# A software-pipelined turn of the edge visits, with transposes in place of identity matmuls

### What is the reference?

```python
xl = (x @ Wl).reshape(n, H, D)              # n = 1250, H = 4, D = 64
xr = (x @ Wr).reshape(n, H, D)
msg = xl[src] + xr[dst]
act = jnp.where(msg > 0, msg, NEG_SLOPE * msg)
e = jnp.einsum('ehd,hd->eh', act, att)
m = jax.ops.segment_max(e, dst, num_segments=n)
p = jnp.exp(e - m[dst])
denom = jax.ops.segment_sum(p, dst, num_segments=n)
alpha = p / (denom[dst] + 1e-16)
out = jax.ops.segment_sum(alpha[..., None] * xl[src], dst, num_segments=n)
x = x + out.reshape(n, HID) @ W_up
x = x + ffn(layernorm(x))                   # dense MLP and 2,048 experts
```

### What does the change do?

The loop body is rotated. TensorE begins a body with the scores of visit `at` and the exponents of visit `before`; then the four rounds of score rows of `at` are interleaved with the destinations and sources of the next visit, `after`; then come that visit's linear part and the sums of `before`. ScalarE's relus move to the next visit likewise. VectorE now runs the exponents and the weighing of `before`, the one-hots of the visit two on (`then`), the first masking, the edges' hots, the second masking, the maxima of `at`, the mask of `after`, and the sums of `before`. The sources' matmuls against the identity become transposes. A score row's matmul contracts 32 partitions instead of 128, the rows come in another order (two heads of one pair of tiles), and the exponents use another PSUM bank. The release of the gather buffers goes by the weighing's own semaphore, and some small tiles get more buffers. The prologue and epilogue are rewritten to match (left out here, as is the rest that only passes one more argument on). Indentation is cut.

```diff
-oh_d = [carve(CH, BF16) for _ in range(2)]
+oh_d = [carve(CH, BF16) for _ in range(U)]
-e_row = carve(WJ)
+e_row = [carve(WJ) for _ in range(2)]
-dcol_c = [carve(T) for _ in range(2)]
+dcol_c = [carve(T) for _ in range(U)]
-m_s = carve(HEADS)
+m_s = [carve(HEADS) for _ in range(2)]
...
-g_free = [sem("g_free_a"), sem("g_free_b")]
...
 later = eng.value_load(n_turns[0:1, 1:2], min_val=NT // U - 1, max_val=MAXV // U - 1)
 def turn(i, n):
     at = [Visit(u, U * i + u, i) for u in range(U)]
     at += [Visit(u, U * i + U + u, i + 1) for u in range(n)]
+    at += [None] * (2 if n == 0 else 0)
     for u in range(U if n else U - 1):
-        both(at[u + 1], at[u], at[u + 2] if u + 2 < len(at) else None)
+        both(at[u + 1], at[u], at[u + 2], at[u + 3])
     return at[U - 1]
-front(Visit(0, 0, 0), Visit(1, 1, 0))
+front(Visit(0, 0, 0), Visit(1, 1, 0), Visit(2, 2, 0))
 with eng.Fori(0, later) as i:
-    turn(i, 2)
+    turn(i, 3)
 last(turn(later, 0))
...
     for b in range(2):
         if b == 0:
             pool.wait_ge(idx_in[u], 16 * n + 16)
-        pool.wait_ge(g_free[b], v + 1)
+        pool.wait_ge(wg_ready[b], v + 1)
         pace = pool.tensor_tensor(pace_pool[:, 2 * u + b:2 * u + b + 1], zero_pool[:], zero_pool[:], ALU.add)
         if b == 1:
...
     if b == 1:
         act.sem_inc(idx_free, 1)
-def act_scores(v):
+def act_scores(par, v):
     act.wait_ge(e_ps, v + 1)
     act.activation(e_row_b, ps[:, 4, 0:WJ], ACT.Copy)
-    act.activation(e_row, ps[:, 4, 0:WJ], ACT.Copy).then_inc(e_copied, 1)
+    act.activation(e_row[par], ps[:, 4, 0:WJ], ACT.Copy).then_inc(e_copied, 1)
+def act_rows(v):
     act.wait_ge(fold_done, v + 1)
     for k in range(2 * HEADS):
+        i, j = k // NJ, k % NJ
+        rows = score_r[:, j // 2, :].rearrange("p (h f n) -> p h f n", h=HEADS, f=2)[:, 2 * i:2 * i + 2, j % 2, :]
         act.wait_ge(bc_ps, 8 * v + k + 1)
-        act.activation(score_r[:, k // HEADS, (k % HEADS) * HT * P:(k % HEADS + 1) * HT * P], banks(ROW_BANK[k % 3]), ACT.Copy)\
+        act.activation(rows, banks(ROW_BANK[k % 3]).rearrange("p (h n) -> p h n", h=2), ACT.Copy)\
             .then_inc(bc_copied, 1)
-def act_factor(v):
+def act_factor(par, v):
     act.wait_ge(m_ready, v + 1)
-    act.activation(m_s, m_d, ACT.Exp).then_inc(ms_ready, 1)
+    act.activation(m_s[par], m_d, ACT.Exp).then_inc(ms_ready, 1)
 def act_weights(v):
     act.wait_ge(z_ready, v + 1)
     act.activation(wgt.rearrange("p t (h s) -> p (t h) s", s=SLOT)[:, :, HD], z_e, ACT.Exp).then_inc(p_ready, 1)
...
-def act_both(at, before, after):
-    act_relu(at.v, 0)
-    act_factor(before.v)
-    act_relu(at.v, 1)
+def act_both(at, before, after, then):
+    act_scores(at.par, at.v)
+    act_factor(before.par, before.v)
     act_weights(before.v)
-    act_scores(at.v)
+    act_rows(at.v)
+    if after is not None:
+        act_relu(after.v, 0)
+        act_relu(after.v, 1)
...
 for s in (drow_free, fold_done):
     dve.sem_inc(s, 1)
-for s in (idx_free, *g_free):
+for s in (idx_free, *wg_ready):
     dve.sem_inc(s, U)
 phase(dve, 1)
-def dve_one_hots(at):
+def dve_entry(at):
     at.load_window(dve)
     at.load_chunk(dve)
+def dve_one_hots(at):
     v, w, c, par = at.v, at.w, at.c, at.par
     dve.wait_ge(drow_in, 16 * v + 16)
-    dve.tensor_scalar(oh_d[par], drow, win_node[:, bass.ds(w, 1)], None, ALU.is_equal)
+    dve.tensor_scalar(oh_d[at.u], drow, win_node[:, bass.ds(w, 1)], None, ALU.is_equal)
     dve.tensor_scalar(xr_w[par].rearrange("p s n -> p (s n)"), xr3[:, bass.ds(w, 1), :, :].rearrange("p o s n -> p (o s n)"),
                       1.0, None, ALU.mult).then_inc(ohd_ready, 1)
-    dve.tensor_scalar(dcol_c[par], dcol[:, bass.ds(c, T)], win_base[:, bass.ds(w, 1)], None, ALU.subtract)
+    dve.tensor_scalar(dcol_c[at.u], dcol[:, bass.ds(c, T)], win_base[:, bass.ds(w, 1)], None, ALU.subtract)
     dve.drain()
     dve.sem_inc(drow_free, 1)
...
 def dve_exponents(v):
     dve.wait_ge(z_ps, v + 1)
     dve.tensor_scalar(z_e.rearrange("p (j f h) -> p f j h", j=NJ, f=TJ),
-                      ps[:, 7, SUMS:SUMS + EH].rearrange("p (f j h) -> p f j h", f=TJ, j=NJ), 80.0, None, ALU.min)\
+                      ps[:, ROW_BANK[2], 0:EH].rearrange("p (f j h) -> p f j h", f=TJ, j=NJ), 80.0, None, ALU.min)\
         .then_inc(z_ready, 1)
 def dve_weigh(u, v, b):
...
         dve.wait_ge(p_ready, v + 1)
     dve.tensor_tensor(wv[:, :, :, 0:HD], gath[u][:, h, 0:HID].rearrange("p t (h d) -> p t h d", h=HEADS),
                       wv[:, :, :, HD:SLOT].broadcast_to((P, HT, HEADS, HD)), ALU.mult).then_inc(wg_ready[b], 1)
-    dve.drain()
-    dve.sem_inc(g_free[b], 1)
-def dve_mask(par, v):
-    dve.tensor_scalar(mask, oh_d[par], -1.0, BIG, ALU.add, ALU.mult)
-def dve_mask_rows(v):
-    for b in range(2):
-        dve.wait_ge(bc_copied, 8 * v + HEADS * (b + 1))
-        rows = score_r[:, b, :].rearrange("p (h n) -> p h n", h=HEADS)
-        dve.tensor_tensor(rows, rows, mask[:, b * HT * P:(b + 1) * HT * P].rearrange("p (h n) -> p h n", h=1)
-                          .broadcast_to((P, HEADS, HT * P)), ALU.add)
+def dve_mask(u):
+    dve.tensor_scalar(mask, oh_d[u], -1.0, BIG, ALU.add, ALU.mult)
+def dve_mask_rows(v, i):
+    dve.wait_ge(bc_copied, 8 * v + HEADS * (i + 1))
+    rows = score_r.rearrange("p b (h n) -> p b h n", h=HEADS)[:, :, 2 * i:2 * i + 2, :]
+    dve.tensor_tensor(rows, rows, mask.rearrange("p (b h n) -> p b h n", b=2, h=1)
+                      .broadcast_to((P, 2, 2, HT * P)), ALU.add)
 def dve_sums(at):
     v, w = at.v, at.w
     av = acc_all[:, bass.ds(w, 1), :, :].rearrange("p o h s -> p (o h) s")
     dve.wait_ge(ms_ready, v + 1)
-    dve.tensor_tensor(av, av, m_s.rearrange("p (h o) -> p h o", o=1).broadcast_to((P, HEADS, SLOT)), ALU.mult)
+    dve.tensor_tensor(av, av, m_s[at.par].rearrange("p (h o) -> p h o", o=1).broadcast_to((P, HEADS, SLOT)), ALU.mult)
     dve.drain()
     dve.wait_ge(sc_ps, v + 1)
     dve.tensor_tensor(av, av, ps[:, 7, 0:HEADS * SLOT].rearrange("p (h s) -> p h s", h=HEADS), ALU.add)
     dve.drain()
-def dve_edge_hots(par):
+def dve_edge_hots(at):
     for t in range(T):
-        last = dve.tensor_scalar(oh_e[par][:, t, :], iota_row[:], dcol_c[par][:, t:t + 1], None, ALU.is_equal)
...
-def dve_both(at, before, after):
-    if before.w is None:
-        before.load_window(dve)
-    dve_mask_rows(before.v)
-    dve_maxima(before)
+def dve_both(at, before, after, then):
+    for x in (before, at):
+        if x.w is None:
+            x.load_window(dve)
     dve_exponents(before.v)
+    if then is not None:
+        dve_entry(then)
     dve_weigh(before.u, before.v, 0)
     dve_weigh(before.u, before.v, 1)
-    dve_mask(at.par, at.v)
-    dve_edge_hots(at.par)
+    if then is not None:
+        dve_one_hots(then)
+    dve_mask_rows(at.v, 0)
+    dve_edge_hots(at)
+    dve_mask_rows(at.v, 1)
+    dve_maxima(at)
     if after is not None:
-        dve_one_hots(after)
-    if at.w is None:
-        at.load_window(dve)
+        dve_mask(after.u)
     dve_sums(before)
...
 def rows_of(m, b):
     return m[:, b * HT * P:(b + 1) * HT * P]
-def pe_destinations(par, at):
+def pe_destinations(at, b):
     v = at.v
-    for b in range(2):
-        if b == 0:
-            pe.wait_ge(ohd_ready, v + 1)
-        if not isinstance(v, int):
-            pe.wait_ge(relu_ready[b], v)
-        for k in range(KH):
-            for s in range(3):
-                pe.matmul(banks(2 * b + k),
-                          xr_w[par][:, s, k * P:(k + 1) * P],
-                          rows_of(oh_d[par], b), start=(s == 0), stop=False, skip_group_check=True)
+    if b == 0:
+        pe.wait_ge(ohd_ready, v + 1)
+    if not isinstance(v, int) or v > 0:
+        pe.wait_ge(relu_ready[b], v)
+    for k in range(KH):
+        for s in range(3):
+            pe.matmul(banks(2 * b + k), xr_w[at.par][:, s, k * P:(k + 1) * P], rows_of(oh_d[at.u], b),
+                      start=(s == 0), stop=False, skip_group_check=True)
 def pe_sources(at, b):
     pe.wait_ge(g_in[at.u][b], 16 * HT * at.n + 16 * HT)
     for k in range(KH):
         for t in range(HT):
             last = pe.matmul(ps[:, 2 * b + k, t * P:(t + 1) * P], gath[at.u][:, b * HT + t, k * P:(k + 1) * P], ident[:],
-                             start=False, stop=(t == HT - 1), skip_group_check=True)
+                             start=False, stop=(t == HT - 1), is_transpose=True, skip_group_check=True)
     last.then_inc(msg_ps[b], 1)
 def pe_linear(u, v):
-    if not isinstance(v, int):
+    if not isinstance(v, int) or v > 0:
         pe.wait_ge(bc_copied, 8 * v)
     for f in range(TJ):
         for j in range(NJ):
...
                              start=False, stop=(k == KH - 1), skip_group_check=True)
     last.then_inc(e_ps, 1)
-def pe_score_rows(v, first=0, end=2 * HEADS):
-    for k in range(first, end):
-        b, h = k // HEADS, k % HEADS
-        if k == 0:
+def pe_score_rows(v, first=0, end=HEADS):
+    for n in range(first, end):
+        if n == 0:
```

(150 more changed lines are left out.)

### Where does the old version spend its time?

How to read it: one execution, slowest core, us unless ns; L and a number is a source line. 1 busy time by engine, 2 the same in 40 slices (tenths; PEclk the granted TensorE clock), 3 DMA queues, 4 the chain that set the end, 5 groups by cost and what they waited for, 6 DMA issues and landing times.

```text
span 1820.3 us, 27573 instructions
## 1 busy us (share of the span) xinstructions
PE 1643.6 (90%) x8989; PEld 1162.4 (64%) x9033; DVE 1310.6 (72%) x3739; ACT 440.5 (24%) x760; POOL 466.1 (26%) x466
## 2 busy tenths in 40 slices
PE   3948999999999999997879999998999999999997
PEld 2625666666666666664467877776667676676764
DVE  6655887787787788885637768677777676776864
ACT  0104444444444444441221121111010000000000
POOL 0028666666766666640000000000000000000000
PEclk9979999999999999998899999998999999999999
DMA  5024333333333333322210000132122111101131
GB/s 183 0 77 113 103 104 100 102 101 103 96 92 101 102 99 105 105 72 106 80 47 26 13 26 13 72 112 106 52 93 77 52 55 69 48 30 52 39 108 43
DMA packets 51846, 140.09 MB, mean 77 GB/s; under 512 B 14492, under 2 KB 18076, under 8 KB 51808
## 3 DMA queue, kind: packets, MB, share of 16 engines
q1 hardware_dynamic: 30688, 75.95, 12.3%
q0 software_dynamic: 21120, 63.66, 12.1%
HBM read 127.22 MB, written 12.35 MB: 77 GB/s over the span
## 4 chain that ended last, share of the span: by engine, by line
PE 47%; DVE 2%; PEld 1%; issue 1%; ACT 1%; DVEq 0%; PEldq 0%; DMA 0%; ACTq 0%; SPq 0%
PE ps L1468 14%; PE ps L1450 14%; PE ps L1413 11%; PE ps L1435 3%; PE ps L1385 2%; PE ps L1459 1%; PE ps L1422 1%; DVE arena L1164 1%; DVE arena L1172 1%; PEld ps L1450 1%; PE ps L1394 0%; PEld ps L1435 0%; ACT arena L615 0%; DVE xs L1030 0%; DVE xs L1190 0%
## 5 line engine op out<-in xcount | busy, mean ns | idle before, releaser
L508 POOL DMA_INDIRECT slot<-xl_rows,arena x176 | 205.2, 1166 | 51.1 <-issue 46.8
L1450 PE MATMUL ps<-arena,slot 128*128 (+1 forms) x960 | 212.7, 383 | 2.9 <-ACT arena L666 2.9
L1468 PE MATMUL ps<-slot,arena 128*128 128x512 f32 x480 | 210.1, 596 | 5.6 <-DVE arena L1184 3.2
L508 POOL DMA_INDIRECT arena<-xl_rows,arena x176 | 201.9, 1147 | 49.7 <-issue 45.2
L575 ACT ACTIVATE arena<-ps 128x512 bf16<-128x512 f32 x352 | 181.6, 604 | 126.8 <-PE ps L1316 126.8
L1450 PEld LDWEIGHTS ps<-arena,slot 128*128 128x128 f32 x960 | 183.4, 192 | 28.6 <-issue 3.7
L1334 PE MATMUL ps<-arena 128*128 128x260 f32 x704 | 180.9, 400 | 19.7 <-DVE arena L949 19.7
L1164 DVE SCALAR_TENSOR_TENSOR arena<-arena 128x128 f32<-128x128 f32 x640 | 171.5, 345 | 12.2 <-DMA arena<-comp_rows 8.3
L1334 PEld LDWEIGHTS ps<-arena 128*128 128x128 f32 x704 | 130.7, 195 | 60.2 <-DVE arena L949 41.5
L1468 PEld LDWEIGHTS ps<-slot,arena 128*128 128x128 f32 x480 | 91.7, 191 | 115.4 <-issue 111.3
L1172 DVE SCALAR_TENSOR_TENSOR arena<-arena 128x128 f32<-128x128 f32 x480 | 136.8, 347 | 8.9
(11 more groups left out here) (241 smaller groups left out, 2355.6 us busy)
## 6 DMA issues: line engine op xcount, KB each, us to landing
arena<-comp_rows SPq DMA_DIRECT2D x40, 576.5 KB, 3.7
arena<-in_dst SPq DMA_DIRECT2D x44, 512.0 KB, 4.2
slot<-in_down_t POOLq DMA_DIRECT2D x3, 2048.0 KB, 8.7
slot<-in_up POOLq DMA_DIRECT2D x3, 2048.0 KB, 8.2
comp_rows<-arena SPq DMA_DIRECT2D x10, 576.5 KB, 2.9
xs<-in_x SPq DMA_DIRECT2D x4, 1024.0 KB, 10.6
out<-xs SPq DMA_DIRECT2D x4, 1024.0 KB
arena<-xl_rows,arena POOLq DMA_INDIRECT x176
```

The costliest lines, as they stand in the source:

```text
L508: pool.indirect_dma_start(gath[u][:, t, :], None, xl_dram[:, :], bass.IndirectOffsetOnAxis(ap=idx[u][:, t:t + 1], axis=0)).then_inc(g_in[u ...
L1450: last = pe.matmul(banks(6, 2)[:, j * GT:(j + 1) * GT], dn_s[q][:, k, j * P:(j + 1) * P], hg[:, k, :], start=(k == 0), stop=(k == KD - 1))
L1468: last = pe.matmul(banks(2 + 2 * i + n), v_t[:, b, i * P:(i + 1) * P], up_s[q][:, b, n * 512:(n + 1) * 512], start=(b == 0), stop=(b == EB ...
```

### What were the times without the change?

| | before |
|---|---|
| median of the timed runs | 1817.63 us |
| the profiled execution, its time | 1822.24 us |
| its span in the trace | 1820.3 us |
| mean granted TensorE clock | 0.975 |
| TensorE busy, span | 1643.6 us (90%) |
| VectorE busy, span | 1310.6 us (72%) |
| ScalarE busy, span | 440.5 us (24%) |
| GpSimd busy, span | 466.1 us (26%) |
| TensorE share of the chain that ended last | 47% |

### What happened to the run time?

The edit saved 0.9% of the run time.

The changed kernel takes 1801.4 us in the median of 5 runs (1798.74 to 1802.36), the kernel before 1817.63 us (1812.21 to 1822.73): a ratio of 0.991, with a 95% interval of 0.9882 to 0.9937. It is faster by 16 us; 82 us were forecast.

A forecast was written before the change was run, and what follows sets the result against it. TensorE set the pace of the visits and VectorE was to become the limit: 16.1 us less 14.1 to 14.2 us, about 1.9 us per visit, over 43 overlapped visits 82 us. Predicted 1735 us, range 1700 to 1775.

The forecast's parts named there:

- VectorE becomes the limit: In the visits, VectorE replaces TensorE as pace-setter, once TensorE needs some 12.8 us per visit; VectorE's instructions stay 12.9 us.
- VectorE's cycle is about 14.1 us: Per visit after the change: 12.9 us of instructions, about 0.9 us of pipeline drains, some 0.3 us of round trip left.
- The round trip was said to be filled by the mask and the sums: Between the last maximum's negation and the weighing, the earlier visit's mask and sums fill most of a 1.8 us gap.
- A visit before takes 16.1 us: Steady stretch of the kernel before: 31 visits in 500 us, TensorE busy 14.7 us and VectorE 12.9 us per visit.
- The transposes take 1.9 us off TensorE: Sources' matmuls cost 3.8 us per visit in two records each; a transpose needs one pass, so TensorE loses about 1.9 us.
- TensorE's idle time, which was expected to close: Next visit's destinations and sources between the rounds of score rows should close most of TensorE's 1.4 us idle per visit.
- GpSimd's gathers stay under the new period, and nothing behind the visits changes: GpSimd's gathers, busy 10.6 us per visit, stay below the new visit period; the part after the visits keeps its time.
- The way it might have got slower: Transposes dear as matmuls, VectorE waiting 3.5 us for score rows: visit 16.4 us, kernel 1831 us; slower by over 0.5%: 0.03.

### Why was the prediction wrong?

The forecast was 82 us less, and 16 us were measured. The main cause: VectorE reads the numbers of a visit's window and chunk from SBUF into registers, and the change put these register loads into the round trip from the maxima through TensorE and ScalarE to the weighing, where VectorE had no queued work left to hide them. They cost 49 us. With the loads moved behind the weighing, and nothing else touched, the changed kernel took 1752.34 us instead of 1801.4 us; with two of them per visit moved ahead of the weighing in the kernel before, that kernel rose from 1819.48 us to 1879.27 us.

Point by point:

- **VectorE becomes the limit.** Right. With the transposes taken back alone, TensorE was busy 37 us more in 500 us of visits and the kernel took 1797.64 us; with 12 idle-time matmuls added per visit, 1797.31 us. Neither changed the period of a turn, 61.7 us.
- **VectorE's cycle is about 14.1 us.** This is the step that failed. It added 12.9 us of instructions, 0.9 us of drains and 0.3 us of round trip, and had no term for the register loads, which have no records and count as no busy time. The round trip was said to be filled by the mask and the sums; it was, and the loads then opened it again, by about 0.95 us between exponents and weighing in every visit and by 1.9 and 0.8 us ahead of the exponents in the first two visits of each turn of four. The cycle came out at 15.42 us. With the loads behind the weighing it was 14.17 to 14.25 us, close to the forecast, though in part by luck: VectorE's instructions took 12.5 us a visit there and its idle time was 1.7 us, where 12.9 and 1.2 us had been added, two errors that cancel.
- **A visit before takes 16.1 us.** Too long: it came from 31 folds counted in 500 us, and the stretch holds a fraction of a visit more. Four visits took 63.25 us, 15.81 each. The 0.3 us are worth 43 x 0.3 = 13 of the 82 us forecast, and with the 49 us of the loads they make 62 of the 66 us that were missing. With 15.81 and 15.42 us the sum is 43 x 0.39 = 17 us, against 16 us measured; with 15.81 and 14.17 to 14.25 it is 67 to 71 us, against 67 us measured with the loads behind the weighing.
- **The transposes take 1.9 us off TensorE.** About right in size: the sources went from 3.7 to 2.2 us a visit, 1.5 us less; with the matmuls put back into the changed kernel they took 4.1 us (136.0 us in 32.8 visits), so there the transposes save 1.9 us. They bought no time, because TensorE spent it waiting for VectorE's maxima: its idle time ahead of the exponents' matmuls went from 4.5 us to 52.7 us in 500 us. So TensorE's idle time, which was expected to close, grew from 1.4 us to 2.3 us a visit. With the loads behind the weighing that wait was 42.6 us, 1.2 us a visit; this is less than the transposes save, so they may be worth something there, which was not tried.
- **GpSimd's gathers stay under the new period, and nothing behind the visits changes.** Right: GpSimd was busy 359.6 us of 500, and 391.0 us when the visit was shorter still. From the last maxima to the end of the span the profiled executions took 980.5 us before and 982.4 us after.
- **The way it might have got slower:** transposes as dear as the matmuls, and VectorE waiting 3.5 us a visit for score rows. Neither came: VectorE's idle time ahead of the maskings was 8.3 us in 500 us, 0.3 us a visit.

In these runs a load was cheap or dear by what stood ahead of it. In the kernel before, the loads followed eight edge hots, 1.65 us of work without a drain, and the one-hots started with no gap. Behind the weighing (2.36 us) two loads left no gap, and four left 0.72 us. Behind the drain of the sums, with VectorE empty, one load showed as 0.86 us of idle time and two, with the loop's branch, as 1.96 us. The section Sequencer Loop of the page Perfetto Trace Analysis of the Trainium skill says that a sequencer pushes engine instructions into a queue and executes control instructions itself; it does not say which of them a register load is. The trace agrees with its being one of the latter, with 0.32 us of idle time ahead of the weighing without the loads against 1.30 us with them. The page DMA: Bandwidth & Descriptors of the Trainium skill (Latency and other measured facts) gives a floor of about 600 ns for a `tensor_load`; the page does not say whether it means a load like these, and the 0.86 us of idle time before the exponents in a turn's second visit, which holds one register load and a drain, does not contradict it.

One thing stays open: a turn's first visit is still 1.4 us longer than the others with the loads out of the way. That visit has the loop's branch on every engine and four loads behind one weighing (0.72 us of gap, and 0.53 us ahead of the exponents); the two were not tried apart. In the kernel before, too, the visit with the branch was the longest, 16.46 us against 15.41 to 15.88 us.

### What carries over to other kernels?

When a change moves a block of code, list what the profile does not count (register loads, waits, drains, branches) and ask of each what the engine has queued ahead of it; here two loads behind 2.36 us of weighing left no gap, and the same two in the gap of a round trip held the weighing up by 1 us. Idle time that the profile puts down to a releaser which had ended a microsecond earlier can be such an uncounted instruction. And take the period of a loop from the starts of one instruction over a whole turn, not from a count in a window: here a turn had four different visits, and their pattern pointed to the cause.

### What did the runs show that was not expected?

TensorE's granted clock fell from 0.99 to 0.92 in the visits of the changed kernel, where the engine stood idle for 2.2 to 2.4 us ahead of the exponents in about half of the visits. The 0.92 is a mean over stretches at 2.4 GHz and at 1.2 GHz: six destination matmuls took 1.47 us where the granted clock was 1.00, and 2.60 us where it was 0.55. In the visits it cost nothing: at 0.99, with extra matmuls in the gap, all four visits of a turn took the same time to 0.05 us. That kernel, and the one with the transposes taken back, ran 4 us less than the changed one (1797.31 and 1797.64 against 1801.4 us); in the profiled executions the part behind the visits was the shorter one, 977.6 and 977.7 against 982.4 us from the last maxima to the end, and why was not looked into.

A register load of VectorE costs 0.7 to 0.9 us where nothing hides it. This is an estimate: one showed as 0.86 us of idle time; two stood in the 1.50 us from the exponents to the weighing; and four stood between the weighing's start at 391.69 us and the one-hots at 394.78 us in the kernel with the loads behind it, 3.1 us, if the first began as the weighing did.
